# Graph layers on one core: 36 of 48 weight products on split operands, and one buffer for y

### What does this kernel compute?

```
h = relu(layernorm(x));  x = x + relu(adj @ (h @ W0) + b0)
h = relu(layernorm(x));  h = relu(adj @ (h @ W1) + b1)
                         x = x + relu(adj @ (h @ W2) + b2)
h = relu(layernorm(x));  T1 = adj @ h;  T2 = 2 * (adj @ T1) - h
                         x = x + h @ K[0] + T1 @ K[1] + T2 @ K[2] + b
h = relu(layernorm(x));  x = x + ((adj @ h) / rowsum(adj)) @ W3
```

### What was edited?

For 36 of the 48 row blocks (all but the last two of each pass) `post` now works on split operands. ScalarE rounds y to fp32r (`y_high`), VectorE subtracts it from y (`y_low`), and TensorE makes three fp32r matmuls of 128 columns for each 128 rows: y_high by w_high, y_high by w_low, y_low by w_high. The weights are split once. The other 12 row blocks keep the float32 product. y, y_high and y_low have one buffer each. `evacuate` waits for the `y_low` of the row block before it (or its `post`, where that is in float32), and `y_high` and `y_low` wait for the `post` of the split row block before. `kept` and `shift` have no buffers of their own any more, `partial` holds six row blocks and not eight, and the order of the steps is worked out anew.

```diff
+WHOLE = {(p, row_at(p, i)) for p in range(PRODUCTS) for i in (BLOCKS - 2, BLOCKS - 1)}
+HALVES = [("y_high", "ACT", 620, "evacuate"), ("y_low", "DVE", 690, "y_high"), ("post", "PE", 800, "y_low")]
-FRONT = [("evacuate", "ANY", 690, None), ("post", "PE", 900, "evacuate")]
+FRONT = [("evacuate", "ANY", 690, None), *HALVES]
...
+    work(("weights_high", 0, 0), "ACT", 960, {("combine", 0, 0)}, 65000)
+    work(("weights_low", 0, 0), "DVE", 960, {("weights_high", 0, 0)}, 70000)
...
-        y = sbuf("y", [P, 2, ROWS])
+        y = sbuf("y", [P, ROWS])
+        y_high = sbuf("y_high", [P, ROWS], F32R)
+        y_low = sbuf("y_low", [P, ROWS], F32R)
+        w_high = sbuf("w_high", [P, WEIGHTS - 1, P], F32R)
...
+        w_low = sbuf("w_low", [P, WEIGHTS - 1, P], F32R)
...
+        def wait_y_free(engine, p, r):
+
+            last = ENDED[ENDED.index((p, r)) - 1]
+            if last[0] == START:
+                return
+            if last in WHOLE:
+                engine.wait_ge(posted, PLACE["PE"]["post", *last])
+            else:
+                engine.wait_ge(y_low_made, PLACE["DVE"]["y_low", *last])
+            if last[0] == 3:
+                engine.wait_ge(transposed, PLACE["PE"]["transpose", *last])
...
+            def y_high_of(p, r):
+                wait_y(act, p, r)
+                if last := split_before(p, r):
                     act.wait_ge(posted, PLACE["PE"]["post", *last])
-                nc.scalar.activation(y[:, parity(p, r), :], acc_bank((p, r, "m")),
-                                     ACT.Copy).then_inc(y_copied, 1)
+                nc.scalar.activation(y_high[:], y[:], ACT.Copy).then_inc(y_high_made, 1)
...
+            def y_low_of(p, r):
+                dve.wait_ge(y_high_made, PLACE["ACT"]["y_high", p, r])
+                if last := split_before(p, r):
                     dve.wait_ge(posted, PLACE["PE"]["post", *last])
-                nc.vector.tensor_tensor(y[:, parity(p, r), :], acc_bank((p, r, "m")), partial[:, r, :],
-                                        ALU.add).then_inc(y_added, 1)
+                nc.vector.tensor_tensor(y_low[:], y[:], y_high[:].bitcast(F32),
+                                        ALU.subtract).then_inc(y_low_made, 1)
...
             def post(p, r):
-                wait_y(pe, p, r)
                 wait_z_free(pe, "post", p, r)
                 if Z_ORDER[0] == ("post", p, r):
-                    pe.wait_ge(weights_made, 2)
+                    pe.wait_ge(weights_split, 2)
+                if (p, r) in WHOLE:
+                    wait_y(pe, p, r)
+                    for s in range(KT):
+                        step = nc.tensor.matmul(subs(z[:])[:, s, :], subs(y[:])[:, s, :],
+                                                w[:, p, :], start=True, stop=True)
+                    step.then_inc(posted, 1)
+                    return
+                pe.wait_ge(y_low_made, PLACE["DVE"]["y_low", p, r])
                 for s in range(KT):
-                    step = nc.tensor.matmul(subs(z[:])[:, s, :], subs(y[:, parity(p, r), :])[:, s, :], POST[p],
-                                            start=True, stop=True)
+                    out = subs(z[:])[:, s, :]
+                    nc.tensor.matmul(out, subs(y_high[:])[:, s, :], w_high[:, p, :], start=True, stop=False)
+                    nc.tensor.matmul(out, subs(y_high[:])[:, s, :], w_low[:, p, :], start=False, stop=False)
+                    step = nc.tensor.matmul(out, subs(y_low[:])[:, s, :], w_high[:, p, :], start=False, stop=True)
                 step.then_inc(posted, 1)
```

More of the change, by code:

```diff
@@ L126 @@
     3: [FRONT[0], ("transpose", "PE", 440, "evacuate"), ("high", "ACT", 620, "transpose"),
-        ("low", "DVE", 690, "high"), ("post", "PE", 900, "transpose"), ("add", "DVE", 690, "post")],
+        ("low", "DVE", 690, "high"), *HALVES, ("add", "DVE", 690, "post")],
     4: FRONT + [("add", "DVE", 690, "post"), ("stats", "DVE", 880, "add"), *NORM[1:]],
@@ L134, with split_before @@
 DEGREE_FIRST, DEGREE_EVERY = 36, 2.45
+SPLIT_ROWS = [row for row in ENDED if row[0] != START and row not in WHOLE]
+def split_before(p, r):
+    n = SPLIT_ROWS.index((p, r))
+    return SPLIT_ROWS[n - 1] if n else None
 def engine_orders():
@@ L170, in engine_orders @@
     work(("small", 0, 0), "DMA", 2000, {("load", 12, 0)}, 0)
-    work(("combine", 0, 0), "DVE", 510, {("small", 0, 0)}, 80000)
+    work(("combine", 0, 0), "DVE", 510, {("small", 0, 0)}, 60000)
+    work(("weights_high", 0, 0), "ACT", 960, {("combine", 0, 0)}, 65000)
+    work(("weights_low", 0, 0), "DVE", 960, {("weights_high", 0, 0)}, 70000)
     for d in range(TILES * DEGREE_PARTS):
@@ L191, in engine_orders @@
             end = step_due(GROUPS[p, r, "m"][-1] + 1) if p != START else -9000
-            if step in ("add", "add_kept", "post_kept", "keep", "transpose") and p in (2, 3):
+            if step in ("add", "add_kept", "post_kept", "keep", "transpose", "post", "y_low", "y_high") and p == 3 or \
+                    step in ("add_kept", "post_kept", "keep", "transpose") and p == 2:
                 back[step] = end + 12000
@@ L197, in engine_orders @@
         for step, e, ns, source in FOLLOW[p]:
+            if (p, r) in WHOLE and step in ("y_high", "y_low"):
+                continue
+            if (p, r) in WHOLE and step == "post":
+                source, ns = "evacuate", 900
             before = {(source, p, r)} if source else {("x", r, 0)} if p == START else {
@@ L203, in engine_orders @@
                 back[step] = min(back[step], bank_due.get((p, r, "m"), 1e9) - 2000)
-                if n >= 2 and ENDED[n - 2][0] != START:
-                    before.add(("post", *ENDED[n - 2]))
+                if ENDED[n - 1][0] != START:
+                    last = ENDED[n - 1]
+                    before.add(("post" if last in WHOLE else "y_low", *last))
+                    if last[0] == 3:
+                        before.add(("transpose", *last))
             if step == "stats" and n >= 2:
@@ L210, in engine_orders @@
                     before.add(("transpose", q, row))
+            if step == "y_high" and (last := split_before(p, r)):
+                before.add(("post", *last))
+            if step == "keep":
+                before.add(("low", p, r))
+            if step == "normalize" and n >= 2 and ENDED[n - 2][0] == 2:
+                before.add(("post_kept", *ENDED[n - 2]))
             if step == "add" and p == 3:
@@ L294, in build @@
         x = sbuf("x", [P, N])
-        partial = sbuf("partial", [P, BLOCKS, ROWS])
+        partial = sbuf("partial", [P, BLOCKS - 2, ROWS])
         raw = sbuf("raw", [P, RAW_SLOTS, KT * ROWS])
@@ L299, in build @@
         adj_row = sbuf("adj_row", [P, DEGREE_SLOTS, DEGREE_COLS])
-        y = sbuf("y", [P, 2, ROWS])
+        y = sbuf("y", [P, ROWS])
+        y_high = sbuf("y_high", [P, ROWS], F32R)
+        y_low = sbuf("y_low", [P, ROWS], F32R)
+        w_high = sbuf("w_high", [P, WEIGHTS - 1, P], F32R)
         t = sbuf("t", [P, 2, ROWS])
         u = sbuf("u", [P, 2, ROWS])
-        kept = sbuf("kept", [P, ROWS])
         w = sbuf("w", [P, WEIGHTS, P])
+        w_low = sbuf("w_low", [P, WEIGHTS - 1, P], F32R)
         b = sbuf("b", [P, BIASES, P])
@@ L311, in build @@
         rstd = sbuf("rstd", [P, 2, KT])
-        shift = sbuf("shift", [P, 2, KT])
         degrees = sbuf("degrees", [P, TILES, DEGREE_PARTS])
-        inverse = sbuf("inverse", [P, TILES])
+        inverse = b[:, 0, :TILES]
         acc = psum("acc", [P, ACCS, ROWS])
@@ L333, in build @@
         y_added = semaphore("y_added")
+        y_high_made = semaphore("y_high_made")
+        y_low_made = semaphore("y_low_made")
+        weights_split = semaphore("weights_split")
         posted = semaphore("posted")
@@ L356, in build @@
         out_stored = semaphore("out_stored")
-        W0, W1, W2, K0, K1, K2, W3 = (w[:, i, :] for i in range(WEIGHTS))
+        W0, W1, W2, K1, K2, W3, K0 = (w[:, i, :] for i in range(WEIGHTS))
         K0_LESS_K2, TWICE_K2 = K0, K2
-        POST = {0: W0, 1: W1, 2: W2, 3: K1, 4: TWICE_K2, 5: W3}
         def columns(tensor, r):
@@ L498, in evacuate, with weights_high @@
                 act.wait_ge(block_used, GROUPS[p, r, "m"][-1] + 1)
-                if last := before(p, r):
+                wait_y_free(act, p, r)
+                nc.scalar.activation(y[:], acc_bank((p, r, "m")),
+                                     ACT.Copy).then_inc(y_copied, 1)
+            def y_high_of(p, r):
+                wait_y(act, p, r)
+                if last := split_before(p, r):
                     act.wait_ge(posted, PLACE["PE"]["post", *last])
-                nc.scalar.activation(y[:, parity(p, r), :], acc_bank((p, r, "m")),
-                                     ACT.Copy).then_inc(y_copied, 1)
+                nc.scalar.activation(y_high[:], y[:], ACT.Copy).then_inc(y_high_made, 1)
+            def weights_high(_, __):
+                act.wait_ge(weights_made, 2)
```

(43 more changed lines are left out.)

### What did one profiled run look like?

How to read it: one execution, slowest core, us unless ns; L and a number is a source line. 1 busy time by engine, 2 the same in 40 slices (tenths; PEclk the granted TensorE clock), 3 DMA queues, 4 the chain that set the end, 5 groups by cost and what they waited for, 6 DMA issues and landing times.

```text
span 1130.4 us, 12642 instructions
## 1 busy us (share of the span) xinstructions
PE 1108.2 (98%) x5120; PEld 921.2 (81%) x5120; DVE 727.2 (64%) x823; ACT 674.7 (60%) x670; POOL 0.7 (0%) x6
## 2 busy tenths in 40 slices
PE   4999999999999999999999999999999999999998
PEld 3778888888888888888888888888888888888886
DVE  6899775665565544777666475544557666549985
ACT  7895666666557665676576566663344443427663
POOL 0000000000000000000000000000000000000000
PEclk9999999999999999999999999999999999999999
DMA  8999798887788989878888897875555665648995
GB/s 332 394 367 371 272 338 315 316 329 277 303 333 318 330 305 334 319 257 301 307 317 322 295 343 283 314 288 200 210 192 215 226 213 197 217 155 335 335 341 217
DMA packets 56219, 328.70 MB, mean 291 GB/s; under 512 B 6241, under 2 KB 6241, under 8 KB 24929
## 3 DMA queue, kind: packets, MB, share of 16 engines
q1 hardware_dynamic: 56160, 327.90, 78.9%
HBM read 325.78 MB, written 2.10 MB: 290 GB/s over the span
## 4 chain that ended last, share of the span: by engine, by line
PE 90%; DVE 4%; DMA 3%; ACT 2%; issue 0%; SPq 0%; DVEq 0%; ACTq 0%
PE acc L741 29%; PE acc L737 28%; PE acc L738 28%; PE z L704 4%; DVE a_low L563 3%; DMA raw<-adj_blocks 2%; ACT a_high L487 1%; DMA adj_row<-adj_rows 1%; PE turned L695 1%; PE z L712 1%; ACT u L520 1%; DVE x L665 0%; DVE g_low L640 0%; DVE u L628 0%; DVE shift L617 0%
## 5 line engine op out<-in xcount | busy, mean ns | idle before, releaser
L563 DVE TENSOR_TENSOR a_low<-raw,a_high 128x2048 fp32r<-128x2048 f32 x244 | 557.6, 2290 | 300.3 <-ACT a_high L487 299.6
L487 ACT ACTIVATE a_high<-raw 128x2048 fp32r<-128x2048 f32 x244 | 466.3, 1913 | 311.1 <-PE acc L741 285.2
L737 PE MATMUL acc<-a_high,g_high 128*128 128x512 f32 x1536 | 604.9, 394 | 14.6 <-DVE g_low L640 14.6
L741 PE MATMUL acc<-a_low,g_high 128*128 128x512 f32 x1536 | 599.7, 390 | 2.8 <-DVE a_low L563 2.6
L738 PE MATMUL acc<-a_high,g_low 128*128 128x512 f32 x1536 | 598.4, 390 | 0.0
L737 PEld LDWEIGHTS acc<-a_high,g_high 128*128 128x128 f32 x1536 | 289.0, 188 | 71.7 <-DVE g_low L640 14.6
L741 PEld LDWEIGHTS acc<-a_low,g_high 128*128 128x128 f32 x1536 | 288.6, 188 | 66.7 <-DVE a_low L563 6.6
L738 PEld LDWEIGHTS acc<-a_high,g_low 128*128 128x128 f32 x1536 | 289.1, 188 | 57.8
L494 ACT ACTIVATE adj_row<-adj_row 128x1024 f32<-128x1024 f32 x128 | 134.2, 1049 | 50.3 <-DMA adj_row<-adj_rows 49.7
L704 PEld LDWEIGHTS z<-w,y 128*128 128x128 f32 x384 | 49.9, 191 | 5.7 <-ACT y L501 1.5
L704 PE MATMUL z<-w,y 128*128 128x128 f32 x384 | 50.7, 275 | 1.0 <-ACT y L501 0.7
(11 more groups left out here) (33 smaller groups left out, 126.3 us busy)
## 6 DMA issues: line engine op xcount, KB each, us to landing
raw<-adj_blocks SPq DMA_DIRECT2D x244, 1024.0 KB, 6.5
adj_row<-adj_rows SPq DMA_DIRECT2D x128, 512.0 KB, 6.4
x<-x_t SPq DMA_DIRECT2D x8, 256.0 KB, 7.4
out_t<-x SPq DMA_DIRECT2D x8, 256.0 KB, 6.8
w<-weights SPq DMA_DIRECT2D x1, 448.0 KB, 7.5
b<-biases SPq DMA_DIRECT2D x1, 256.0 KB, 8.8
```

The costliest lines, as they stand in the source:

```text
L487: nc.scalar.activation(a_high[:, l % SPLIT_SLOTS, :], raw[:, l % RAW_SLOTS, :], ACT.Copy).then_inc(high_split, 1)
L563: nc.vector.tensor_tensor(a_low[:, l % SPLIT_SLOTS, :], raw[:, l % RAW_SLOTS, :], a_high[:, l % SPLIT_SLOTS, :].bitcast(F32), ALU.subtract ...
L737: nc.tensor.matmul(out, g_high[p % 2][:, g_at], high, start=first and k == 0, stop=False)
L741: step = nc.tensor.matmul(out, g_high[p % 2][:, g_at], low, start=False, stop=last and k == KT - 1)
```

### How fast was the old version?

| what | value |
|---|---|
| time, median of 3 runs | 1133.72 us (1132.42 to 1135.08) |
| time of the profiled execution | 1132.17 us |
| span of its profile | 1130.4 us |
| TensorE (PE) busy | 1108.2 us, 98% |
| weight loads (PEld) busy | 921.2 us, 81% |
| VectorE (DVE) busy | 727.2 us, 64% |
| ScalarE (ACT) busy | 674.7 us, 60% |
| mean granted TensorE clock | 1.0 of full speed |
| chain that ended last | PE 90%, DVE 4%, DMA 3%, ACT 2% |

### Faster or slower?

Run time went up by 1.7%.

| what | before | after |
|---|---|---|
| time, median (6 runs each) | 1133.04 us | 1151.83 us |
| ratio to before, 95% interval | | 1.0167 [1.0152, 1.0182] |
| time of the profiled execution | 1132.17 us | 1153.85 us |
| span of its profile | 1130.4 us | 1152.1 us |

A forecast was written before the change was run, and what follows sets the result against it. TensorE, busy 98% of the span, was taken to bound the kernel. Twelve fp32r matmuls (0.80 us) replacing a float32 `post` (0.89 us) save 3.2 us over 36 row blocks: 1133.7 - 3.2 = 1130.5 us, range 1126 to 1150 us.

The forecast's parts named there:

- the strongest way to a slower end: In split `post`, each instruction with its own weight load takes at least 0.11 us: 15.5 us more, 1149 us; slower 0.38.
- The worse rival: In split `post`, 128-column fp32r matmuls take a float32 matmul's 0.22 us: near 1198 us; held less likely, outside the range.
- The longer way to z: From bank to z, y_high and y_low add some 1.5 us per split row block, mostly hidden behind big products.
- new waits: TensorE waiting because y_high and y_low lengthen the way to z; 0 to 2 us allowed in all.

### Why was the prediction wrong?

**The main cause.** The prediction took a 128-column fp32r matmul for 0.067 us, and with it twelve of them for 0.80 us against 0.89 us for the float32 product. All but the first take 0.11 us each, because each brings a weight load of its own, and a load of 128 columns takes 0.11 us; the stream of the 128 moving columns, 0.06 us, hides behind it. So the split product takes 1.29 us, and with the late start of the next big matmul it costs some 0.45 us more than the float32 product in each of 36 row blocks. With one of the three products left out, and all the rest of the change kept, the kernel took 1135.98 us in place of 1151.83: 15.9 of the 18.8 us.

**The step that failed.** The prediction shrank the 0.23 us of a 512-column matmul in proportion to its columns and added a small fixed part. That row can't tell the price of 128 columns: with 512 the stream (0.23 us) is longer than the load (0.11 us) and hides it, with 128 it is the other way round. One distance in the chain after shows the proportional price: the first of the twelve matmuls, 0.06 us, whose weights had been loaded during the 512 columns ahead of it. Loads of 64 columns with the same 128 moving columns brought the distance to 0.06 us, 64 moving columns with a full load left it at 0.11 us, and 256 moving columns with one load replaced two of 128 and saved 15.7 us. The distance is the longer of two times, the load and the stream of the matmul ahead of it, and here it is the load. "TensorE: Matmul & The Clock Gate" of the Trainium skill, in its section "LDWEIGHTS (loading the stationary operand)", gives the load as P / 1.2 ns for P columns, whatever the number of rows; worked out from it, an estimate is 107 ns for 128 and 53 ns for 64. The traces agree, with 0.11 us and 0.06 us (all loads here have 128 rows). The section "Back-to-back issue gap" of the same page of the Trainium skill says that the distance in a stream of loads and matmuls is set by both; that agrees as well, but the 81 ns that it gives for 128 columns is not what this case measured, 0.11 us.

**The other side that the prediction named.** As the strongest way to a slower end it named just this: an instruction with a weight load of its own doesn't go under the 0.11 us that every 128-column record showed before, transposes and float32 halves alike, for 15.5 us and 1149 us. That was the case, and its size held. The rows spoke for it rather than for the forecast: every kind of record with 128 columns stood at 0.11 us, and none was faster, while the 0.067 us came from a shape in which the load doesn't show. But that the size held to the hundredth was in part luck. Those records are float32, and they don't show the load as the fp32r ones do: the first record of a float32 `post` takes 0.11 us with its weights loaded ahead, where the first fp32r one takes 0.06, and the big matmul behind takes its usual 0.23 us, not 0.29. So a float32 record needs 0.11 us by itself, as much as a load, and no run here tells why. The worse rival, 0.22 us for an instruction and 1198 us, didn't come.

**The longer way to z.** The prediction put 22 and 25 us on ScalarE and VectorE beside TensorE and allowed up to 2 us of new waits. The work was 22.6 and 24.7 us and did stay off the path for the most part: with one of the three products left out, the kernel still does all of that work, and it lies 3.1 us above the kernel before, 1.4 to 4.9 us by its interval. The range ended at 1150 us, which had room for the load but hardly for these 3 us too.

Part of the 3.1 us lies on TensorE itself. From the end of the big matmul ahead of a `post` to the end of the tenth behind it, the traces give 3.17 us with the float32 product, 3.22 us with two fp32r products and 3.67 us with three (medians over every `post` with at least twenty big matmuls behind it). So two products still cost 0.05 us more than float32, some 1.7 us over 36 row blocks, most of it in big matmuls behind the `post` that follow each other a few ns slower; why they do isn't shown. That would leave about 1.4 us for new waits, inside the 0 to 2 us allowed, but the interval of the 3.1 us is wider than that. Where the rest lies isn't settled: the profiled execution with two products took 1132.94 us, only 0.8 us more than the profiled one before, and TensorE waited no longer in it (16.9 us in all against 18.5). No run took the single buffers or the extra copies away by themselves.

### What carries over to other kernels?

In these traces an fp32r matmul follows the one ahead of it after the longer of two times: its own weight load, and the stream of the one ahead. So where each instruction loads its own weights, count loads as well as columns: here 128 stationary columns load in 0.11 us, about as long as 256 moving columns take (0.12 us). Three fp32r instructions in place of one float32 matmul of two records lost at 128 columns; whether they gain with more columns for each load wasn't run. Take the price of an instruction from a row of the same shape and number format, not from a longer one scaled down. Moving two right-hand sides of 128 columns past one load took 15.7 us off the changed kernel (with its two products left unsummed), while fp32r in place of a float32 record took nothing off the 0.11 us.

### What did the runs show of the hardware?

- A 128 x 128 weight load holds short fp32r matmuls at 0.11 us each; with 64 stationary columns it is 0.06 us.
- Float32 records of 128 columns take 0.11 us each as well, but the first of a burst, with its weights loaded ahead, takes 0.11 us too: there the load isn't shown to be the limit.
- 64 moving columns behind a full load take 0.11 us, no less than 128.
- The first of a burst of short fp32r matmuls takes 0.12 us (256 columns), 0.06 us (128) or 0.03 us (64), in proportion to its columns, as 0.23 us for 512 is. The first long matmul after a burst takes 0.29 us (behind 128 columns) or 0.31 us (behind 64) instead of 0.23: the load that was hidden ahead of the burst shows behind it.
